# A state's two decays behind the relus of an expert step, on ScalarE's queue

## The chip, the cores and the metric

The kernel runs on one core of a Trainium2 chip. The metric is device microseconds for one execution; three executions of the kernel before gave 1407.28, 1407.61 and 1408.67 us, the median is 1407.61 us.

## What is computed

Eight batches of 750 tokens of 256 channels go through three parts. Pairs of tokens are normalised and projected (375 rows of 256). A state space mixer adds, for each of 32 states and 256 channels, a scan along the 375 rows. Eight gated experts (256 to 1024 to 256, relu) add to that.

```python
h = relu(layernorm(x.reshape(B, T // 2, 512))  @ W.T + b)
# mixer
u, delta, BC = split(layernorm(h) @ W_in.T); u = conv4(u); delta = softplus(delta)
state = state * exp(delta * A) + B_n * u     # a scan over T, for each of 32 states n
y = sum over n of state * C_n
h = h + (y + u * D) @ W_out.T
# experts
w = p * (p > 0.5), p = sigmoid(layernorm(h) @ Wg + bg)
h = h + sum over e of w[e] * (relu(xn @ W1[e] + b1[e]) @ W2[e] + b2[e])
```

(gamma and beta scale and shift the normalised pairs ahead of the product with W and are left out here; xn is layernorm(h).)

## The kernel before

Each engine has its own program, written out by hand, and semaphores tie them together. The heart is `phase`, which each engine has: **stage f** of it runs the 64 expert steps of batch f (8 experts times 8 slices of 128 hidden units) and, woven between them, the mixer of batch f+1, six expert steps ahead of itself. There are eight stages, 0 to 7. Batch 0's mixer runs in a prologue with the loading and splitting of the expert weights (the first 226 us), and stage 7 has no mixer beside it. Stages 1 to 4 are two turns of a loop over a pair of stages; the others are written out.

**An expert step s** is this. TensorE multiplies x by a slice of W1 into one of two PSUM banks Z (`first`, L597, six float16 matmuls, since both x and the weights are split in a high and a low half). ScalarE's `relu` reads Z twice: to float32 (L828) and to float16 (L830). GpSimd's `low` subtracts the two (L1359) and so makes the low half of the hidden rows. TensorE's `second` multiplies the rows of step s-3 by a slice of W2 into O (L611, nine matmuls). It waits for `low` of that step, so GpSimd has about three steps for it. After the eighth slice ScalarE's `evacuate` copies O out with the gate as its scale (L839, three pieces, two steps into the next expert), and GpSimd's `gather` adds these to the sum (L1370).

**A state n** of the mixer takes: two decays exp(delta * A_n) on ScalarE (L809, one for each half of the channels, into one of three buffers), the row of B_n and the row of C_n, each spread over 128 partitions by a DMA of SyncE's queue (L371), and on VectorE for each half `drive` (L1150), `scan` (L1161) and `weigh` (L1174). GpSimd then adds the result to y (L1347). `at_state(n)` spreads the 32 states over 60 steps: state n's decays are due in step at_state(n)-1, its addition in at_state(n)+2. These times t count a batch's own mixer steps; the expert step beside them is s = t - 6. A decay waits until the scan of state n-3 has freed its buffer, a scan waits for its decay, `weigh` writes into one of four buffers, and GpSimd's addition stands in its queue ahead of the `low` of the same step.

Beside the states each engine has chores of the mixer in fixed steps: TensorE projects the next tokens (L435, t = 23, 27, 32), the rows, u and delta (t = 45 to 52) and the mixer's output (L505, t = 58 and 59, the first after all 32 additions to y). ScalarE moves each result out of the PSUM bank C (L702 tokens, L767 the second part of the mixer's output), in the same step. VectorE adds it to the residual (L1093), then makes statistics and the next rows, and in state 15 adds a bias row to the new tokens (L985, `token_sum`). L780 is a small exp of the gates.

**ScalarE's order in a step before** is: the chores `behind` and `ahead`, then `decays`, then the two relus, then an evacuation where one is due. In `phase`, `timeline` names the batches whose mixer has a part in step s.

Of the kernel before, what the change touches and what calls it, by code (L numbers as in the profile page):

```python
# [80 lines left out]
def at_state(n):  # L81
    return AT_STATE + (n * STATE_STEPS) // NS
# [11 lines left out]
def behind_first(s):  # L94

    return s + TURN - 64 - max(LATE - s // 8, 0)


def timeline(f, s, left):

    parts = [(0, f, s + TURN, False)] if s + TURN < POST else []
    if isinstance(f, int) and f == 0:
        parts += [(1, 1, t, True) for t in range(behind_first(s - 1) + 1, behind_first(s) + 1)]
    elif left:
        parts.append((1, f + 1, s + TURN - 64, left > 1))
    if left > 1 and s + TURN >= 128 - EARLY:
        parts.append((2, f + 2, s + TURN - 128, False))
    return parts
# [28 lines left out]
def build(nc, x, x_t, tok_w, tok_b, chan, win, wout, bg, w1, w2, b2, out):  # L137
    with ExitStack() as ctx:
# [139 lines left out]
        def lows_done(eng, upto):  # L278

            by_vector = sum(n < upto for n in BY_VECTOR)  # L280
            if upto - by_vector > 0:
                eng.wait_ge(S["wlo_done"], 2 * (upto - by_vector))
            if by_vector > 0:
                eng.wait_ge(S["wlo_vector"], by_vector)
# [137 lines left out]
        def _(pe):  # L422
# [206 lines left out]
            def phase(f, par, left, old):  # L629

                for s in range(STEPS):
                    for _, b, t, more in timeline(f, s, left):
                        chore(b, t)
                        if more:
                            chore_ahead(b + 1, t)
                    first(f, par, s)
                    seconds(f, s, old)
                release()
# [54 lines left out]
        def _(act):  # L693
# [99 lines left out]
            def decays(b, s):  # L793

                for n in range(NS):
                    if s == at_state(n) - 1:
                        if n == 0:
                            if isinstance(b, int) and b == 0:
                                act.wait_ge(S["a_ready_neg"], 1)
                                act.wait_ge(S["a_cleared"], 1)  # L800
                                act.wait_ge(S["delta_first"], 1)
                            else:
                                act.wait_ge(S["delta_ready"], b + 1)
                        for h in range(DH):
                            if n == 0 and h == 1 and isinstance(b, int) and b == 0:
                                act.wait_ge(S["delta_ready"], 1)
                            if n >= DR or not (isinstance(b, int) and b == 0):
                                act.wait_ge(S["scan_done"], 2 * (NS * b + n - DR) + h + 1)
                            fn(decay[:, n % DR, h, 1:T], dl[:, h, 1:T], ACT.Exp,  # L809
                               scale=a_s[:, h, n:n + 1]).then_inc(S["decay_ready"], 1)  # L810

            def mixer(b, s, more, par):
                behind(b, s, par)
                if more:
                    ahead(b + 1, s, 1 - par)
                decays(b, s)

            def next_gates(b):
                act.wait_ge(S["evac_done"], NT * E * b + 1)
# [3 lines left out]
            def relu(f, s):  # L823
                e, j = s // HJ, s % HJ
                act.wait_ge(S["z_ready"], STEPS * f + s + 1)
                act.wait_ge(S["lo_done"], STEPS * f + s + 1)
                args = dict(bias=hb_s[:, e, j:j + 1], scale=zs[:, e:e + 1])
                fn(h32[:, s % HR, :], Z[:, s % ZR, 0:T], ACT.Relu, **args)  # L828
                act.wait_ge(S["mm2_done"], STEPS * f + s + 1)
                fn(hp[0][:, s % HR, 0:T], Z[:, s % ZR, 0:T], ACT.Relu, **args).then_inc(S["relu_done"], 1)  # L830

            def evacuate(f, e):

                act.wait_ge(S["mm2_done"], STEPS * f + HJ * (e + 1) + HR)
                act.wait_ge(S["gcur_ready"], f + 1)
                for t in range(NT):
                    b, cols = rows(t)
                    act.wait_ge(S["acc_done"], NT * (E * f + e) + t + 1)
                    fn(tmp[:, t, :], O[0:P, b, cols], ACT.Copy,  # L839
                       scale=gcur[:, t, e:e + 1]).then_inc(S["evac_done"], 1)  # L840

            def experts(f, s, old):
                relu(f, s)
                if s == LAG - 1 and old:
                    evacuate(f - 1, E - 1)
                if s % HJ == LAG - 1 and s > HJ:
                    evacuate(f, s // HJ - 1)

            def square_weights(t):

                e, kind = TENSORS[t]
                hi = (w1p if kind == 0 else w2p)[0][:, e, :, :].rearrange("p a b -> p (a b)")
                act.wait_ge(raw_in[SLOT[t]], 16 * SLOT[:t + 1].count(SLOT[t]))
                if e >= E - 2:

                    lows_done(act, max(n for n in range(2 * E) if SLOT[n] == 2 + 2 * kind) + 1)

                fn(hi, raw[SLOT[t]], ACT.Square, accum_out=ssq[:, kind, e:e + 1]).then_inc(S["sq_done"], 1)
# [7 lines left out]
            def weight_high(t):  # L866
                e, kind = TENSORS[t]
                hi = (w1p if kind == 0 else w2p)[0][:, e, :, :].rearrange("p a b -> p (a b)")
                act.wait_ge(S["scale_done"], t + 1)
                fn(hi, raw[SLOT[t]], ACT.Copy, scale=s_w[:, kind, e:e + 1]).then_inc(S["whi_ready"], 1)  # L870

            def scale_weights(t):
                if t in BY_VECTOR:
                    return
                e, kind = TENSORS[t]
                r = raw[SLOT[t]]
                act.wait_ge(S["whi_ready"], t + 1)
                fn(r, r, ACT.Copy, scale=s_w[:, kind, e:e + 1]).then_inc(S["ws_ready"], 1)
# [8 lines left out]
            def prepare(s):  # L887

                for t in range(1, 2 * E):
                    if t in AT_LOAD and s == AT_LOAD[t]:  # L890
                        load_weights(t)
                    if s == at_tensor(t) and t > 1:
                        square_weights(t)
                    if s == at_tensor(t) + TO_TOTAL:
                        total_out(t)
                    if s == at_tensor(t) + TO_HIGH:
                        weight_high(t)
                    if s == at_tensor(t) + TO_COPY:
                        scale_weights(t)
# [16 lines left out]
            for t in range(-EARLY, TURN):  # L916
                if t == AT_T2[0]:
                    lows_done(act, 2 * E)
                mixer(0, t, True, 0)
                if 64 - EARLY <= t <= 64 + behind_first(-1):  # L920
                    mixer(1, t - 64, True, 1)
                if t == 0:
                    weight_high(0)
                    square_weights(1)
                    scale_weights(0)
                prepare(t)
                if t == 4:
                    act.wait_ge(S["bias_psum"], 1)
                    fn(ssr[:, 2, :], total_b, ACT.Copy, scale=WCAP ** -2,
                       bias=1e-30).then_inc(S["bias_total"], 1)  # L930
# [3 lines left out]
            def phase(f, par, left, old):  # L934
                for s in range(STEPS):
                    for ahead_by, b, t, more in timeline(f, s, left):
                        mixer(b, t, more, (ahead_by % 2) ^ par)
                    experts(f, s, old)

            phase(0, 0, 2, False)  # L940
            with act.Fori(1, NB - 3, 2) as i:
                phase(i, 1, 2, True)
                phase(i + 1, 0, 2, True)
# [570 lines left out]
```

## Time and profile before

| what | us |
|---|---|
| three executions, median | 1407.61 |
| the profiled execution, its own time | 1409.29 |
| its span, first to last instruction | 1407.4 |
| TensorE busy | 1260.6 |
| VectorE busy | 1109.6 |
| ScalarE busy | 1096.8 |
| GpSimd busy | 1076.2 |

The granted TensorE clock was 0.949 of full speed over the whole span, and 1.00 in the stretches of the stages quoted below. The span is 1.9 us shorter than the execution's own time. Busy shares are means over a prologue, eight stages and a tail with different limits, so the rows below are read stage by stage. Names are the program's: `fa` is one large tile that holds the hidden rows in both precisions, the sums and half of the split x; `hs` holds the weighed states; `V` is the PSUM tensor of u and the driven states.

### The profile page before, as it was taken

The page shows a single profiled execution, that of the slowest core. Times are in us where ns is not written, and L with a number is a line of the kernel's source. Part 1 is how long each engine was busy: PE and PEld are TensorE (multiplying, and loading weights), DVE is VectorE, ACT ScalarE, POOL GpSimd, SP SyncE. Part 2 cuts the span into 40 slices and gives each one's busy share as a digit, 9 for nine tenths or more (in the row PEclk, how much of TensorE's full clock was granted, in tenths as well). Part 3 has the DMA queues.
Part 4 walks back from the last instruction along what each step waited for, and adds up shares of the span by engine and source line. Part 5 has one row for each costly group of instructions (what it writes and reads, how often), then busy time and mean ns, then how long its engine had stood idle before and what let it go on. Part 6 is the DMA issues. An engine that isn't in the chain of part 4 may idle for free. (4 is left out here: it accounts for less than half of the span.)

```text
span 1407.4 us, 27487 instructions
## 1 busy us (share of the span) xinstructions
PE 1260.6 (90%) x8572; PEld 906.1 (64%) x8572; DVE 1109.6 (79%) x1975; ACT 1096.8 (78%) x2021; POOL 1076.2 (76%) x1054
## 2 busy tenths in 40 slices
PE   6456566989999999999899998999999999999997
PEld 4234334667767676767677776777676776777775
DVE  3787769999899989997999799998999799920000
ACT  2786856778878888788888887888888888966674
POOL 1365555978788878897899888887888789975554
PEclk8657677999999999999999999999999999999999
DMA  8475523433243424432443244342434244400000
GB/s 262 115 241 146 165 59 93 114 94 99 73 118 94 106 67 116 101 100 59 117 128 89 75 100 119 86 104 68 112 102 99 56 105 109 105 1 12 1 1 12
DMA packets 99000, 134.57 MB, mean 96 GB/s; under 512 B 9700, under 2 KB 96167, under 8 KB 98846
## 3 DMA queue, kind: packets, MB, share of 16 engines
q1 hardware_dynamic: 92286, 122.23, 33.8%
q10 hardware_dynamic: 6560, 10.49, 2.3%
q8 instruction: 72, 1.18, 0.3%
q14 instruction: 82, 0.67, 0.2%
HBM read 128.84 MB, written 3.84 MB: 94 GB/s over the span
## 5 line engine op out<-in xcount | busy, mean ns | idle before, releaser
L611 PE MATMUL O<-w_hi,fa 128*128 128x256 f16 x3072 | 576.7, 273 | 36.0 <-POOL fa L1359 35.2
L1359 POOL TENSOR_TENSOR fa<-fa 128x375 f16<-128x375 f32 x512 | 448.5, 889 | 119.9 <-ACT fa L830 118.6
L1161 DVE TENSOR_TENSOR_SCAN V<-decay,V 128x375 f32<-128x375 f32 x492 | 457.7, 930 | 32.5 <-ACT decay L809 32.0
L828 ACT ACTIVATE fa<-Z,hb_s,zs 128x375 f32<-128x375 f32 x512 | 344.3, 672 | 150.2 <-PE Z L597 149.3
L1347 POOL TENSOR_TENSOR y<-y,hs 128x750 f32<-128x750 f32 x224 | 369.7, 1650 | 86.9 <-DVE hs L1174 86.9
L611 PE MATMUL O<-w_lo,fa 128*128 128x256 f16 x1536 | 418.5, 272 | 0.0
L611 PEld LDWEIGHTS O<-w_hi,fa 128*128 128x128 f16 x3072 | 300.4, 98 | 112.3 <-POOL fa L1359 55.4
L830 ACT ACTIVATE fa<-Z,hb_s,zs 128x375 f16<-128x375 f32 x512 | 345.0, 674 | 2.4 <-PE O L611 2.4
L809 ACT ACTIVATE decay<-dl,chan_s 128x374 f32<-128x374 f32 x512 | 284.0, 614 | 6.8 <-DVE V L1161 6.0
L1150 DVE TENSOR_TENSOR V<-brow,V 128x375 f32<-128x375 f32 x512 | 268.8, 525 | 16.6 <-DMA brow<-bc_kept 16.6
L1174 DVE TENSOR_TENSOR hs<-crow,V 128x375 f32<-128x375 f32 x492 | 262.5, 534 | 2.0 <-DMA crow<-bc_kept 1.5
L597 PE MATMUL Z<-fa,w_hi 128*128 128x375 f16 x1024 | 246.5, 323 | 4.2 <-issue 4.2
L597 PE MATMUL Z<-x2a,w_hi 128*128 128x375 f16 x1024 | 248.7, 325 | 1.1 <-ACT fa L830 0.6
L611 PEld LDWEIGHTS O<-w_lo,fa 128*128 128x128 f16 x1536 | 149.7, 97 | 36.5
L597 PE MATMUL Z<-x2a,w_lo 128*128 128x375 f16 x512 | 166.4, 325 | 0.0
L597 PE MATMUL Z<-fa,w_lo 128*128 128x375 f16 x512 | 165.3, 323 | 0.0
L1370 POOL TENSOR_TENSOR fa<-fa 125x256 f32<-125x256 f32 x192 | 144.4, 780 | 2.3 <-ACT fa L839 2.3
L584 PE MATMUL Z<-hs,ident 128*128 128x375 f32 x128 | 76.4, 740 | 67.7 <-DVE hs L1174 37.1
L597 PEld LDWEIGHTS Z<-fa,w_hi 128*128 128x128 f16 x1024 | 99.5, 98 | 54.4 <-issue 10.3
L597 PEld LDWEIGHTS Z<-x2a,w_hi 128*128 128x128 f16 x1024 | 99.9, 99 | 52.9 <-issue 7.4
L584 PEld LDWEIGHTS Z<-hs,ident 128*128 128x128 f32 x128 | 32.3, 277 | 95.9 <-DVE hs L1174 34.0
L839 ACT ACTIVATE fa<-O,gcur 125x256 f32<-125x256 f32 x192 | 76.9, 482 | 2.7 <-PE O L611 2.7
(172 smaller groups left out, 1034.6 us busy)
## 6 DMA issues: line engine op xcount, KB each, us to landing
brow<-bc_kept SPq DMA_DIRECT2D x256, 187.5 KB, 3.1
crow<-bc_kept SPq DMA_DIRECT2D x256, 187.5 KB, 3.1
x_tok<-in_x SPq DMA_DIRECT2D x42, 125.0 KB
xu<-in_x_t SPq DMA_DIRECT2D x21, 250.0 KB, 3.4
fa<-in_w ACTq DMA_DIRECT2D x4, 1024.0 KB, 5.7
w_hi<-in_w ACTq DMA_DIRECT2D x3, 1024.0 KB, 5.2
w_lo<-in_w ACTq DMA_DIRECT2D x3, 1024.0 KB, 5.6
out<-fa SPq DMA_DIRECT2D x8, 375.0 KB
```

The source lines that it names most:

```text
L584: last = mm(y_sum[:, h, :], ident[:, :], hs[:, n % SL, h, :], start=(n == 0), stop=(n == NS - 1))
L597: last = mm(Z[:, s % ZR, 0:T], w1p[wp][:, e, k, j * 128:(j + 1) * 128], x2[par][xp][:, k, :], start=(n == 1), stop=(n == 3 * DH))
L611: last = mm(O[:, b, cols], hp[hq][:, s % HR, t * P:t * P + 128], w2p[wp][:, e, j, :], start=(j == 0 and n == 0 and t != 1), stop=(j == HJ ...
L809: fn(decay[:, n % DR, h, 1:T], dl[:, h, 1:T], ACT.Exp, scale=a_s[:, h, n:n + 1]).then_inc(S["decay_ready"], 1)
L828: fn(h32[:, s % HR, :], Z[:, s % ZR, 0:T], ACT.Relu, **args)
L830: fn(hp[0][:, s % HR, 0:T], Z[:, s % ZR, 0:T], ACT.Relu, **args).then_inc(S["relu_done"], 1)
L1150: v.tensor_tensor(drv[:, h, :], brow[:, n % 2, :], u[:, h, :], ALU.mult).then_inc(S["driven"], 1)
L1161: v.tensor_tensor_scan(kept, decay[:, n % DR, h, :], drv[:, h, :], 0.0, ALU.mult, ALU.add).then_inc(S["scan_done"], 1)
L1174: v.tensor_tensor(hs[:, n % SL, h, :], crow[:, n % 2, :], drv[:, h, :], ALU.mult).then_inc(S["weighed"], 1)
L1347: g.tensor_tensor(y[:, :, :], y[:, :, :], hs[:, n % SL, :, :], ALU.add).then_inc(S["y_added"], 1)
L1359: g.tensor_tensor(hp[1][:, s % HR, 0:T], h32[:, s % HR, :], hp[0][:, s % HR, 0:T], ALU.subtract).then_inc(S["lo_done"], 1)
L1370: g.tensor_tensor(acc[:, t, :], acc[:, t, :], tmp[:, t, :], ALU.add).then_inc(S["acc_done"], 1)
```

## The change

In `mixer`, ScalarE's program loses its last call, `decays(b, s)`. In the prologue the call stands right behind each `mixer` call, so nothing moves there. In `phase` it stands behind `experts(f, s, old)`, that is, behind the two relus of the step and behind the evacuation where there is one.

```diff
             def mixer(b, s, more, par):
                 behind(b, s, par)
                 if more:
                     ahead(b + 1, s, 1 - par)
-                decays(b, s)
...
                 mixer(0, t, True, 0)
+                decays(0, t)
                 if 64 - EARLY <= t <= 64 + behind_first(-1):
                     mixer(1, t - 64, True, 1)
+                    decays(1, t - 64)
...
                     for ahead_by, b, t, more in timeline(f, s, left):
                         mixer(b, t, more, (ahead_by % 2) ^ par)
                     experts(f, s, old)
+                    for _, b, t, more in timeline(f, s, left):
+                        decays(b, t)
```

No instruction is added or taken away, and the queues of TensorE, VectorE, GpSimd and SyncE stand as they did. Two places of ScalarE's queue show the move. The first is in the first stage of the loop's pair, at t = 23 (s = 17): L702 takes the new tokens out, the decays are those of state 15, and the relus are those of steps 17 and 18. L808 and L825 rows set a register for a wait. Before:

```order
L702 ACTIVATE h<-C,xrs 125x256
L808 ISA
L809 ACTIVATE decay<-dl,chan_s 128x374
L808 REGISTER_ALU
L809 ACTIVATE decay<-dl,chan_s 128x374
L825 REGISTER_ALU
L828 ACTIVATE fa<-Z,hb_s,zs 128x375
L830 ACTIVATE fa<-Z,hb_s,zs 128x375
```

and in the changed kernel, whose lines in this part count one less:

```order
L702 ACTIVATE h<-C,xrs 125x256
L824 REGISTER_ALU
L827 ACTIVATE fa<-Z,hb_s,zs 128x375
L829 ACTIVATE fa<-Z,hb_s,zs 128x375
L808 ISA
L809 ACTIVATE decay<-dl,chan_s 128x374
L808 REGISTER_ALU
L809 ACTIVATE decay<-dl,chan_s 128x374
```

The decays of state 15 have moved behind the relus of step 17, still ahead of those of step 18. The second place is at s = 2 of the same stage (t = 8, state 7), where an evacuation is due as well. Before:

```order
L780 ACTIVATE ssq<-ssq 125x24
L808 ISA
L809 ACTIVATE decay<-dl,chan_s 128x374
L808 REGISTER_ALU
L809 ACTIVATE decay<-dl,chan_s 128x374
L825 REGISTER_ALU
L828 ACTIVATE fa<-Z,hb_s,zs 128x375
L830 ACTIVATE fa<-Z,hb_s,zs 128x375
L834 ISA
L838 ISA
L839 ACTIVATE fa<-O,gcur 125x256
```

and in the changed kernel:

```order
L829 ACTIVATE fa<-Z,hb_s,zs 128x375
L833 ISA
L837 ISA
L838 ACTIVATE fa<-O,gcur 125x256
L837 REGISTER_ALU
L838 ACTIVATE fa<-O,gcur 125x256
L837 REGISTER_ALU
L838 ACTIVATE fa<-O,gcur 125x256
L808 ISA
L809 ACTIVATE decay<-dl,chan_s 128x374
L808 REGISTER_ALU
L809 ACTIVATE decay<-dl,chan_s 128x374
```

Here the decays have moved behind two relus and three pieces of the evacuation. Of a stage's 32 states four, those with t = 0, 8, 32 and 40, are due in such a step.

## Rows read from the trace of the kernel before

**Rows 1.** Busy time of the engines, stretch of stage 4; us, busy (xinstructions)
```profile
832.00:983.00 151.00, 145.01 (x1049) 106.09 (x1049) 140.41 (x248) 124.59 (x243) 129.50 (x127) 1.00 0.39 96
```
**Rows 2.** Who waited for whom in stage 4: us in total, times, longest
```profile
POOL y L1347 <- DVE hs L1174: 12.9, 15, 2.5
...
POOL fa L1359 <- ACT fa L830: 8.6, 7, 3.1
PE O L611 <- POOL fa L1359: 5.8, 6, 1.4
DVE h L1093 <- ACT xh L767: 5.4, 1, 5.4
...
DVE V L1161 <- ACT decay L809: 2.7, 2, 1.5
```
**Rows 3.** TensorE in order of time, its last two stalls of stage 4
```profile
870.40 0.28 PE L611 MATMUL O<-w_hi,fa 128*128 128x256 f16 x1 [0.74 <-POOL fa L1359]
...
909.08 0.28 PE L611 MATMUL O<-w_hi,fa 128*128 128x256 f16 x1 [1.26 <-POOL fa L1359]
```
**Rows 4.** GpSimd, its last idle time ahead of the stall at 909.08
```profile
897.02 1.78 POOL L1347 TENSOR_TENSOR y<-y,hs 128x750 f32<-128x750 f32 x1 [1.04 <-DVE hs L1174]
```
**Rows 5.** ScalarE in order of time, steps 17 to 20 of stage 4
```profile
873.83 1.09 ACT L809 ACTIVATE decay<-dl,chan_s 128x374 f32<-128x374 f32 x2
...
878.40 1.12 ACT L809 ACTIVATE decay<-dl,chan_s 128x374 f32<-128x374 f32 x2
879.40 0.68 ACT L828 ACTIVATE fa<-Z,hb_s,zs 128x375 f32<-128x375 f32 x1
...
880.50 1.12 ACT L809 ACTIVATE decay<-dl,chan_s 128x374 f32<-128x374 f32 x2
```
**Rows 6.** TensorE, last matmul of `first` of step 17 in stage 4
```profile
873.92 0.32 PE L597 MATMUL Z<-x2a,w_lo 128*128 128x375 f16 x1
```
**Rows 7.** VectorE in order of time, state 15 in stage 4
```profile
875.50 0.93 DVE L1161 TENSOR_TENSOR_SCAN V<-decay,V 128x375 f32<-128x375 f32 x1
...
876.78 3.75 DVE L985 TENSOR_TENSOR h<-h,tokb_r 125x256 f32<-125x256 f32 x1
```
**Rows 8.** GpSimd in order of time, the same stretch
```profile
876.00 1.71 POOL L1359 TENSOR_TENSOR fa<-fa 128x375 f16<-128x375 f32 x2
877.67 1.78 POOL L1347 TENSOR_TENSOR y<-y,hs 128x750 f32<-128x750 f32 x1
879.40 0.85 POOL L1359 TENSOR_TENSOR fa<-fa 128x375 f16<-128x375 f32 x1
880.71 0.91 POOL L1359 TENSOR_TENSOR fa<-fa 128x375 f16<-128x375 f32 x1 [0.46 <-ACT fa L830]
```
**Rows 9.** ScalarE, last decays of stage 4 (state 31)
```profile
944.40 1.17 ACT L809 ACTIVATE decay<-dl,chan_s 128x374 f32<-128x374 f32 x2
```
**Rows 10.** VectorE, the first scan and the last weighing of state 31
```profile
945.18 0.94 DVE L1161 TENSOR_TENSOR_SCAN V<-decay,V 128x375 f32<-128x375 f32 x1
...
947.89 0.55 DVE L1174 TENSOR_TENSOR hs<-crow,V 128x375 f32<-128x375 f32 x1
```
**Rows 11.** GpSimd, the last addition to y in stage 4
```profile
950.92 1.51 POOL L1347 TENSOR_TENSOR y<-y,hs 128x750 f32<-128x750 f32 x1
```
**Rows 12.** TensorE, the mixer's output behind it
```profile
952.78 1.89 PE L505 MATMUL C<-wout_s,y 128*125 128x256 f32 x8
```
**Rows 13.** ScalarE in order of time, step 2 of stage 3
```profile
691.09 1.10 ACT L809 ACTIVATE decay<-dl,chan_s 128x374 f32<-128x374 f32 x2
...
694.25 0.69 ACT L828 ACTIVATE fa<-Z,hb_s,zs 128x375 f32<-128x375 f32 x1
```
**Rows 14.** VectorE, first scan of state 7 in stage 3, and L985 of that stage
```profile
692.46 0.93 DVE L1161 TENSOR_TENSOR_SCAN V<-decay,V 128x375 f32<-128x375 f32 x1
...
727.89 0.41 DVE L985 TENSOR_TENSOR h<-h,tokb_r 125x256 f32<-125x256 f32 x1
```
**Rows 15.** TensorE in stage 3, its one stall for GpSimd
```profile
721.51 0.28 PE L611 MATMUL O<-w_hi,fa 128*128 128x256 f16 x1 [0.34 <-POOL fa L1359]
```

## The prediction

> **What bounds the kernel now.** I read the busy times by stretch first, then the list of who waited for whom, then the engines in order of time. In the stretch of stage 4, 151.00 us long, TensorE is busy 145.01 us, VectorE 140.41, GpSimd 129.50 and ScalarE 124.59 [rows 1]. So TensorE sets the pace, with some 6 us of idle time to gain or add to, and VectorE is close behind. TensorE's idle time is 5.8 us, six waits, all for `low` on GpSimd [rows 2]. The last two are 0.74 us at 870.40 and 1.26 us at 909.08, and from there to the end of the stage it does not stall again [rows 3].
>
> Why is `low` late? GpSimd works in order, and an addition to y stands ahead of the `low` of its step. GpSimd waited 12.9 us in this stage for VectorE's weighed states, 15 times [rows 2]. The last such wait ahead of the stall at 909.08 ended at 897.02 [rows 4], and the time between shows no gap on GpSimd. So the stall follows from VectorE: it hands over its state at 897, GpSimd works off a queue of 12 us, TensorE goes on at 909. VectorE in turn waits 5.4 us, once, until ScalarE hands over the mixer's output, and 2.7 us for decays, at the stage's end [rows 2]; it is busy nearly all the time between. The loop is closed by TensorE, whose work after 909 gives that output. The loop is VectorE, GpSimd, TensorE, and stages 1, 2, 4 and 5 repeat it within some tenths.
>
> ScalarE is in this loop in only one way: a decay that comes later than VectorE wants it. Its relus are not: GpSimd waits for them 8.6 us a stage [rows 2], but none of these waits lies between 897.02 and 909.08 [rows 4].
>
> **The change, part by part.** Nothing is added. Each pair of decays trades places with a pair of relus.
>
> *Relus earlier.* A pair of decays takes 1.00 us (878.40 to 879.40) and a pair of relus 1.10 us (879.40 to 880.50) [rows 5]. A relu pair behind decays can come up to 1.00 us earlier, if its Z is ready. What is that worth on the path? Nothing by the rows above, since TensorE's late `low`s stand behind additions that wait for VectorE. Bounds: nothing, and the whole 5.8 us of a stage's waits; I take nothing, by [rows 4].
>
> *Decays later.* They come 1.10 us later, more where ScalarE had been early. For state 15: the last matmul of step 17 ends at 873.92 + 0.32 = 874.24 [rows 6]. The relus run from there to 875.34, and the decays, now at 873.83 [rows 5], start at 875.34, 1.51 us later. From the start of a pair of decays that VectorE waits for to its scan takes 945.18 - 944.40 = 0.78 us [rows 9, 10]. So the scan comes at 876.12 where it stood at 875.50 [rows 7]: **0.62 us late**. That VectorE is late elsewhere in the middle of stages 1, 2, 4 and 5 I don't expect: read in the same way, the other decays up to state 28, also the four behind an evacuation, still come ahead of the scans that need them.
>
> *What VectorE does next.* Behind that scan stands L985, which adds two tensors of SBUF. It took 3.75 us, 876.78 to 880.53 [rows 7], where the same instruction took 0.41 us in stage 3 [rows 14]. GpSimd was busy without a gap until 879.40 + 0.85 = 880.25 and then idle 0.46 us until a relu was there [rows 8]. L985 ended 0.28 us into this gap: it seems to wait for GpSimd to pause. With the change the relus of step 19 no longer stand behind decays at 878.40 [rows 5]; they end near 879.6, so that `low` of step 19 follows at once. GpSimd's pause then comes 0.85 us later, at 881.10, and L985 ends at 881.38, **0.85 us late**. The 0.62 us of its later start disappears in this wait. I take 0.85 us, with 0.62 and 0.85 as the ends if it goes on waiting. All of it reaches 897 and so the stall at 909.08. For four stages (1, 2, 4, 5): 4 x 0.85 = 3.4 us.
>
> *Stage 3.* Here TensorE starts late behind the loop's turn and VectorE is less behind: its scan of state 7 at 692.46 stands 1.37 us behind the start of its decays at 691.09 [rows 13, 14]. State 7 is one of the four with an evacuation. The evacuation now ends at 694.25 [rows 13] and can end at most 1.00 us earlier, so the decays start between 693.25 and 694.25, and the scan comes, 0.78 us behind, at 694.03 to 695.03: 1.6 to 2.6 us late. TensorE stalled for GpSimd at 721.51 already [rows 15], so it passes on. I take the middle, 2.1 us.
>
> *The end of a stage.* Decays 29 to 31 are waited for before, and come 1.1 to 1.9 us later. The last addition to y ran from 950.92 to 952.43 and TensorE took y up at 952.78 [rows 11, 12], a margin of 0.35 us. The weighed state for it was there at 947.89 + 0.55 = 948.44 [rows 10] and so comes at 950.3 at most, still ahead of 950.92. VectorE's own lateness is covered by the 5.4 us that it waits next [rows 2]. If that cover and margin went, each stage would lose about 0.5 us more, 3 us in all. I take nothing.
>
> *Prologue, stages 0, 6 and 7.* In the prologue no instruction moves. In stage 0 L985 is bounded by GpSimd work that does not move. In stage 6 decays are waited for, but states wait behind GpSimd's queue for some microseconds. Stage 7 has no decays. I take nothing for all four.
>
> **The sum**: 3.4 + 2.1 = 5.5 us. The profiled execution's 1409.29 us become 1414.8 (its span, 1407.4, becomes 1412.9). The median of the runs stands 1.7 us below the profiled execution, so the forecast for it is **1413.1 us**, 0.4% slower.
>
> **The port, by the row and by the rule.** In the row L985 meets three borders between GpSimd's instructions, at 876.86 (the middle of the pair), 877.67 and 879.40, and gets in at none [rows 7, 8]. The Trainium skill (SBUF — State Buffer, "SBUF: two separate sides") says that a VectorE instruction with two SBUF inputs and a GpSimd instruction share a port pair as an exclusive lock held for one instruction, whoever starts first. By that rule L985 would wait only for the instruction that it meets. This trace does not agree at 876.78 and does at 727.89.
>
> **Rivals.**
> 1. *L985 gets in (faster).* With its later start L985 arrives at 877.40, 0.27 us ahead of the border at 877.67 [rows 8], no longer 0.08 us ahead of one. If it gets in there, as in stage 3 [rows 14], it ends near 878.0, 2.5 us earlier than before. The stall at 909.08 goes, 1.26 us in each of four stages [rows 3], and more cannot be had, since the stalls up to 870.40 lie ahead of it. 4 x 1.26 = 5.0 us less, 2.1 more in stage 3: 1407.6 - 2.9 = **1404.7 us**. For it: stage 3's row. Against: three missed borders in one row. This is also what the page's rule would give. Chance 0.28.
> 2. *The lateness is absorbed (no change).* GpSimd or VectorE finds room between 881 and 897, where GpSimd still waits for VectorE, and what is left is stage 3 in part: 0 to 2.1 us, **1408.7 us**. For it: a relu that comes earlier also drains GpSimd's queue earlier. Against: no gap on GpSimd ahead of the stall. Chance 0.27.
> 3. *Stage 3 loses L985's luck too.* Its 0.41 us [rows 14] become 3.75, and nearly all of the 3.3 us reaches TensorE, on top of the forecast and of what stage 3's delay of 0.85 adds: 1413.1 + 4.1 = **1417.2 us**. Chance 0.15, and the forecast proper has 0.30.
>
> **How the numbers follow.** The likeliest case is the forecast, 1413.1; its own range by the bounds (0.62 to 0.85 a stage, 1.6 to 2.6 in stage 3, up to 0.5 a stage at the ends) is 1411.7 to 1416. The range for 8 in 10 takes in most of rival 1 and rival 3: 1403.8 to 1417.3. A measurement of this kernel can tell about 0.2%, 2.8 us, from no change. Faster by more than that: rival 1 with most of its chance, 0.24. Within: rival 2 and the weaker part of rival 1, 0.32. Slower: 0.44.
>
> **What would show it.** In the profile after: the decays of state 15 start some 1.5 us later beside the first stall-free step; L985's rows in stages 1, 2, 4 and 5 are near 4 us and end just behind a pause of GpSimd (forecast) or below 1 us (rival 1); the stall near 909 has grown from 1.26 to about 2.1 us or is gone; TensorE in stage 3 stalls near 721.51 by 2 us more; VectorE's waits for decays grow above 2.7 us a stage while GpSimd's waits for relus shrink from 8.6. The prediction is wrong if TensorE stalls for `low` behind relus, if it waits ahead of L505, or if the stalls up to 870.40 change by more than some tenths.

## The result and the profile after

The changed kernel took 1415.61 us, the median of five executions (1414.58 to 1415.91), against 1407.61 for the kernel before. The ratio is 1.0052 (95% interval 1.0037 to 1.0066): 7.3 us slower (5.2 to 9.3 by the interval), where 5.5 were forecast. The profiled execution took 1414.58 us, its span is 1412.7 (1407.4 before), so the two profiled executions differ by 5.3 us, near the lower end of that interval.

I compare the kernels by the length of a stage, from TensorE's first `first` matmul of a stage to that of the next. The scatter can be seen from the kernel before run again (the control in the table further down): at most 0.25 us for a stage, 0.4 for the four stages 1, 2, 4 and 5 together. That is one repetition; differences of a few tenths are read with care.

| stage | 0 | 1 | 2 | 3 | 4 | 5 | 6 |
|---|---|---|---|---|---|---|---|
| before | 156.76 | 150.70 | 153.84 | 145.50 | 151.16 | 150.52 | 136.78 |
| after | 156.62 | 150.84 | 154.34 | 150.26 | 151.03 | 150.81 | 137.19 |

So the time did not come from where the sum had most of it. Stages 1, 2, 4 and 5 lost 0.8 us together (3.4 forecast), with stage 4 by itself 0.13 shorter, and stage 3 lost 4.8 (2.1 forecast). The busy times by stretch say the same: stage 3, then stage 4, before and after (TensorE, its weight loads, VectorE, ScalarE, GpSimd):

```profile
686.40:832.10 145.70, 143.83 (x1050) 106.48 (x1047) 134.19 (x245) 124.68 (x243) 127.12 (x125) 1.00 0.39 97
```
```profile
686.40:836.60 150.20, 144.52 (x1049) 106.22 (x1046) 136.77 (x243) 125.19 (x242) 126.91 (x124) 1.00 0.38 94
836.60:987.60 151.00, 144.90 (x1049) 106.27 (x1049) 140.11 (x249) 125.26 (x242) 129.60 (x127) 1.00 0.36 96
```

Stage 4 is as [rows 1]. In stage 3 VectorE is busy 2.6 us more, though it has no more to do.

**Stage 4 after.** Who waited for whom, to be read beside [rows 2]:

```profile
POOL y L1350 <- DVE hs L1177: 14.0, 16, 2.8
...
POOL fa L1362 <- ACT fa L829: 7.4, 8, 2.1
PE O L611 <- POOL fa L1362: 6.0, 7, 1.2
DVE V L1164 <- ACT decay L809: 5.1, 4, 2.3
...
DVE h L1096 <- ACT xh L767: 3.6, 1, 3.6
```

VectorE waits for decays 5.1 us in place of 2.7, and for the mixer's output 3.6 in place of 5.4: what it loses at the stage's end, the next wait gives back. GpSimd waits less for relus, 7.4 us in place of 8.6, and TensorE's waits for `low` are no shorter, 6.0 in place of 5.8. TensorE's last stalls in order of time, beside [rows 3]:

```profile
874.92 0.28 PE L611 MATMUL O<-w_hi,fa 128*128 128x256 f16 x1 [0.74 <-POOL fa L1362]
```
```profile
896.44 0.28 PE L611 MATMUL O<-w_hi,fa 128*128 128x256 f16 x1 [0.41 <-POOL fa L1362]
913.86 0.28 PE L611 MATMUL O<-w_hi,fa 128*128 128x256 f16 x1 [1.25 <-POOL fa L1362]
```

The stall of 0.74 us at 870.40 is at 874.92 now. I use the 4.52 us between them to lay the two stages on each other. The stall at 909.08 would be at 913.60 and is at 913.86, with the same length: 0.26 us later. The stall of 0.41 us at 896.44 is new. (Over the whole stage even the 0.26 us are made up: an earlier stall, 1.42 us at 862.60 before, is 1.17 at 867.11.) Why 0.26 and not 0.85? ScalarE first, step 17, beside [rows 5]:

```profile
878.80 0.66 ACT L827 ACTIVATE fa<-Z,hb_s,zs 128x375 f32<-128x375 f32 x1 [0.35 <-PE Z L597]
879.37 0.66 ACT L829 ACTIVATE fa<-Z,hb_s,zs 128x375 f16<-128x375 f32 x1
879.91 1.10 ACT L809 ACTIVATE decay<-dl,chan_s 128x374 f32<-128x374 f32 x2
```

Then VectorE, beside [rows 7], and GpSimd, beside [rows 8]:

```profile
880.62 0.94 DVE L1164 TENSOR_TENSOR_SCAN V<-decay,V 128x375 f32<-128x375 f32 x1 [0.52 <-ACT decay L809]
881.47 0.53 DVE L1153 TENSOR_TENSOR V<-brow,V 128x375 f32<-128x375 f32 x1
881.90 3.99 DVE L988 TENSOR_TENSOR h<-h,tokb_r 125x256 f32<-125x256 f32 x1
885.82 0.54 DVE L1177 TENSOR_TENSOR hs<-crow,V 128x375 f32<-128x375 f32 x1
886.27 0.28 DVE L993 TENSOR_SCALAR h<-h 125x256 f32<-125x256 f32 x1
886.48 0.93 DVE L1164 TENSOR_TENSOR_SCAN V<-decay,V 128x375 f32<-128x375 f32 x1
```
```profile
883.92 1.70 POOL L1362 TENSOR_TENSOR fa<-fa 128x375 f16<-128x375 f32 x2
888.37 1.51 POOL L1350 TENSOR_TENSOR y<-y,hs 128x750 f32<-128x750 f32 x1 [2.75 <-DVE hs L1177]
```
```profile
901.82 1.78 POOL L1350 TENSOR_TENSOR y<-y,hs 128x750 f32<-128x750 f32 x1 [1.05 <-DVE hs L1177]
```

L988 is L985 of the kernel before. The scan of state 15 comes at 880.62 - 4.52 = 876.10 on the clock of before, 0.60 us late, and L988 starts as late. It ends at 885.89, and 880.53 + 4.52 = 885.05, so its end is 0.84 us late; that much was forecast. It again ends 0.27 us into GpSimd's pause, which begins at 885.62. What was not forecast stands behind it: L993 takes 0.28 us. Before, the same instruction ran beside a `low` of GpSimd, from 880.71 to 881.62, and took 0.86:

```profile
880.91 0.86 DVE L990 TENSOR_SCALAR h<-h 125x256 f32<-125x256 f32 x1
881.68 0.93 DVE L1161 TENSOR_TENSOR_SCAN V<-decay,V 128x375 f32<-128x375 f32 x1
```

Now GpSimd is idle there. So the scan behind it comes at 886.48 where it would be at 881.68 + 4.52 = 886.20, only 0.28 us late, and the handover of [rows 4] at 901.82 where it would be at 901.54, again 0.28 late.

**Stage 3 after.** TensorE's stalls for `low`, in place of the single 0.34 us of [rows 15]:

```profile
716.25 0.28 PE L611 MATMUL O<-w_hi,fa 128*128 128x256 f16 x1 [1.12 <-POOL fa L1362]
721.20 0.28 PE L611 MATMUL O<-w_hi,fa 128*128 128x256 f16 x1 [0.90 <-POOL fa L1362]
724.06 0.28 PE L611 MATMUL O<-w_hi,fa 128*128 128x256 f16 x1 [0.74 <-POOL fa L1362]
```
```profile
745.58 0.28 PE L611 MATMUL O<-w_hi,fa 128*128 128x256 f16 x1 [0.42 <-POOL fa L1362]
763.02 0.28 PE L611 MATMUL O<-w_hi,fa 128*128 128x256 f16 x1 [1.25 <-POOL fa L1362]
```

They sum to 4.4 us, and all five stand in stage 4 as well, within 0.7 us of the same places (1.17, 0.90, 0.74, 0.41 and 1.25 us there). Before, stage 3 had been 5.66 us shorter than stage 4, with 0.34 us of such stalls against 5.8; now it runs much like the others and is 0.77 us shorter. VectorE in stage 3, state 7 and L988, beside [rows 14]:

```profile
694.50 0.94 DVE L1164 TENSOR_TENSOR_SCAN V<-decay,V 128x375 f32<-128x375 f32 x1 [2.15 <-ACT decay L809]
```
```profile
731.04 4.00 DVE L988 TENSOR_TENSOR h<-h,tokb_r 125x256 f32<-125x256 f32 x1
```

The stage begins at 685.21, before it began at 685.27. The scan of state 7 stands 9.29 us behind that; before, 692.46 - 685.27 = 7.19. It is 2.10 us late, as forecast. But L988, 0.41 us in this stage before, takes 4.00. That is what the third rival said, here on top of the forecast's wait for state 7.

### The profile page after: what moved, and what is told of

It is laid out like the page before. It is cut to its first block and busy times, and to the rows that moved or that the text cites. A ratio compares the mean times of both kernels' runs of the same rounds, so it can differ in the third digit from the quotient of the medians.

```text
span 1412.7 us, 27487 instructions
## 1 busy us (share of the span) xinstructions
PE 1259.7 (89%) x8572; PEld 905.9 (64%) x8572; DVE 1111.5 (79%) x1975; ACT 1099.9 (78%) x2021; POOL 1076.8 (76%) x1054
## 5 line engine op out<-in xcount | busy, mean ns | idle before, releaser
L1350 POOL TENSOR_TENSOR y<-y,hs 128x750 f32<-128x750 f32 x224 | 373.8, 1669 | 99.6 <-DVE hs L1177 99.4
```

Source lines behind the costliest of these rows:

```text
L1350: g.tensor_tensor(y[:, :, :], y[:, :, :], hs[:, n % SL, :, :], ALU.add).then_inc(S["y_added"], 1)
```

## The experiments

Theory at first: the loss is state 7 (stage 3) and state 15 (L985 in each stage), and nothing else. Rivals: the earlier relus cost by themselves; the ends of the stages cost; L985 only shields or only loses time.

Most kernels differ from the changed one in which states' decays stand behind the relus:

```diff
-            def decays(b, s):
+            def decays(b, s, front):
...
-                    if s == at_state(n) - 1:
+                    if s == at_state(n) - 1 and front == (n in (7,)):
...
                     ahead(b + 1, s, 1 - par)
+                decays(b, s, True)
...
-                        decays(b, t)
+                        decays(b, t, False)
```

(7,) is the set in front; `n not in (...)` is used where the set behind is the smaller one. In these kernels L985 is L989. L985 runs three times a stage, for three parts of the tokens; "L985" without more is the first of them, the one in state 15. All lengths in us; "1, 2, 4, 5" is the sum of four stages, "0, 6" of two.

| kernel | median | ratio to before, 95% | 1, 2, 4, 5 | 3 | 0, 6 | L985 in 3 | in 4 |
|---|---|---|---|---|---|---|---|
| before | 1407.61 | | 606.22 | 145.50 | 293.54 | 0.41 | 3.75 |
| after | 1415.61 | 1.0052 (1.0037 to 1.0066) | 607.02 | 150.26 | 293.81 | 4.00 | 3.99 |
| control, before again | 1411.99 | 0.9999 (0.9991 to 1.0008) | 606.62 | 145.46 | 293.49 | 0.41 | 3.77 |
| A: 7 in front | 1413.94 | 1.0026 (1.0013 to 1.0039) | 607.62 | 147.95 | 293.93 | 4.00 | 3.99 |
| B: 15 in front | 1414.52 | 1.0029 (1.0015 to 1.0042) | 607.25 | 149.97 | 293.89 | 4.61 | 4.61 |
| C: 7, 15 in front | 1413.48 | 1.0020 (1.0006 to 1.0033) | 607.19 | 148.00 | 293.87 | 4.61 | 4.62 |
| D: only 7, 15 behind | 1416.37 | 1.0042 (1.0025 to 1.0059) | 607.46 | 149.55 | 293.66 | 3.14 | 3.16 |
| E: only 28 to 31 behind | 1411.62 | 1.0000 (0.9991 to 1.0010) | 606.73 | 145.46 | 293.35 | 0.41 | 3.74 |
| F: only 7 behind | 1414.42 | 1.0037 (1.0024 to 1.0051) | 606.90 | 149.40 | 293.62 | 3.75 | 3.75 |
| G: only 0 to 6, 8 to 14 behind | 1411.15 | 1.0008 (0.9998 to 1.0019) | 606.29 | 147.64 | 293.57 | 3.76 | 3.77 |
| H: before, no first L985 | 1404.06 | 0.9945 (0.9930 to 0.9959) | 601.02 | 146.11 | 289.80 | none | none |
| I: after, no first L985 | 1411.32 | 0.9999 (0.9989 to 1.0008) | 603.84 | 149.82 | 293.09 | none | none |
| K: before, L985 in state 16 | 1402.90 | 0.9957 (0.9943 to 0.9971) | 599.06 | 145.50 | 292.91 | 0.42 | 0.42 |
| L: after, L985 in state 16 | 1421.60 | 1.0095 (1.0080 to 1.0109) | 612.82 | 151.41 | 293.31 | 4.89 | 4.89 |

Each ratio is to the kernel before run beside it, whose median was between 1407.6 and 1411.6, so kernels are compared by ratios and by stage lengths, not by medians. Stage lengths are from one profiled execution each. In the four stages B, C, E and F, in which state 15 is in time, are 0.5 to 1.0 us above the kernel before.

**A, B and C: part of the move undone.**

> The changed kernel with state 7's decays alone put back in front of the step's relus and evacuation. Theory (two places: state 7 in stage 3, and state 15 with L985 in every stage with a next batch): VectorE's 2.15 us wait for state 7's decays in stage 3 goes, L985 stays near 4.0 us in all of stages 1 to 5, TensorE's stalls in stage 3 shrink from 4.4 to about 2 us: 1413.2 us, 2.4 below the change. Rival (the whole move counts, as relus that come earlier shift GpSimd's pauses): within 1 us of the change, 1415.6. Rival (the end of a stage, states 28 to 31): 1415.6.

> The changed kernel with state 15's decays alone put back in front. Theory: L985 is back at 3.75 us in stages 1, 2, 4 and 5, as it meets GpSimd as before; in stage 3 it gets in at 0.4 us if it needs only state 15's place, while the 2.15 us for state 7 stay: stage 3 loses 2.4 us instead of 4.6, the others nothing: about 1412.5 us. Rivals as in the run before: 1415.6.

> The changed kernel with the decays of states 7 and 15 back in front, 30 of 32 states still behind. Theory: all of the loss goes, within 1 us of the kernel before, 1408. Rival (the whole move counts): 1413 to 1415.6. Rival (end of a stage): 1415.6, as states 28 to 31 stay behind.

State 7 back in front (A) takes 2.3 us off stage 3, 150.26 to 147.95, and nothing off the others. State 15 back in front (B) takes nothing off: VectorE no longer waits 0.52 us, but L985 then takes 4.61 us and ends at the same place. With both in front (C) stage 3 stays 2.5 us longer than before, so "7 and 15, and nothing else" fell here. The row for it, VectorE in stage 3 of C:

```profile
730.40 4.61 DVE L989 TENSOR_TENSOR h<-h,tokb_r 125x256 f32<-125x256 f32 x1
```

State 7 is on time, state 15 too, and L985 still does not get in. The four stages are 1.0 us longer than before though neither state is late, so the 0.8 us of the changed kernel there cannot be put down to state 15.

**D, E, F and G: part of the move done alone.**

> The kernel before with the decays of states 7 and 15 alone put behind. Theory: all of the loss is there, 1415 us within 1 us. Rival (the whole move counts) and rival (end of a stage): below 1410.

> The kernel before with the decays of the last four states, 28 to 31, alone put behind. Theory: VectorE's waits for decays at the end of a stage grow from 2.7 to 4.5 us, its wait for the mixer's output shrinks from 5.4 to 3.6, and the time stays that of the kernel before within 1 us. Rival (the end of a stage costs): 3 us more.

> The kernel before, with the two decays of state 7 alone behind the relus and the evacuation. Theory: the two costs of stage 3 add up. State 7's wait alone costs stage 3 some 2.3 us (the changed kernel's stage 3 of 150.26 less the 147.95 that it had with state 7 back in front), so the stage takes 147.8 us if L985 still gets in with 0.4 us, and about 150 if the later VectorE now misses, since the decays before L985 are then read at other times. The other stages stay within 0.2 us. 1409 to 1412 us in all against 1407.6 (or 1 to 5 us over the kernel before in the same job). Rival: stage 3's cost needs state 15 or the earlier relus too; then stage 3 stays at 145.5 to 146.

> The kernel before, with the decays of states 0 to 6 and 8 to 14 behind the relus, and all others in front. Neither state 7 nor 15 is late here, yet all relus ahead of L985 come earlier. Theory: what made L985 miss in stage 3 with states 7 and 15 in front (4.61 us there, 0.41 before) lies in the first half: then L985 takes 3.4 us or more in stage 3 and the stage some 148.0 us, the others within 0.3 us of before: about 2.5 us more in all. Rival: it is the relu pair of step 19, which stood behind the decays of state 16 and so gave GpSimd its pause; that pair is where it was here, so that L985 keeps 0.41 us in stage 3 and 3.75 us elsewhere, and the time is that of the kernel before, within 1 us.

D comes near the whole loss: 4.1 us in stage 3, 1.2 in the four others, with L985 at 3.14 to 3.16 us, 0.6 less than before, since it starts later and GpSimd's pause is where it was. E settles the end of a stage: VectorE waits 4.6 us for the last decays there in place of 2.7, and no stage is longer. F with state 7 alone costs stage 3 3.9 us, of which VectorE's wait is 2.27:

```profile
695.93 0.94 DVE L1165 TENSOR_TENSOR_SCAN V<-decay,V 128x375 f32<-128x375 f32 x1 [2.27 <-ACT decay L809]
```

The rest is L985, 3.75 us in stage 3. G shows that rest by itself: no decay comes late, the four stages are as before (+0.07), and stage 3 takes 147.64, 2.1 us more, with L985 at 3.76. The same stretch of VectorE and GpSimd in G and, of GpSimd, in the kernel before:

```profile
729.36 3.76 DVE L989 TENSOR_TENSOR h<-h,tokb_r 125x256 f32<-125x256 f32 x1
```
```profile
728.59 1.72 POOL L1363 TENSOR_TENSOR fa<-fa 128x375 f16<-128x375 f32 x2
730.25 1.79 POOL L1351 TENSOR_TENSOR y<-y,hs 128x750 f32<-128x750 f32 x1
731.99 0.85 POOL L1363 TENSOR_TENSOR fa<-fa 128x375 f16<-128x375 f32 x1
733.31 0.91 POOL L1363 TENSOR_TENSOR fa<-fa 128x375 f16<-128x375 f32 x1 [0.47 <-ACT fa L830]
```
```profile
727.12 1.89 POOL L1359 TENSOR_TENSOR fa<-fa 128x375 f16<-128x375 f32 x2
728.97 1.83 POOL L1347 TENSOR_TENSOR y<-y,hs 128x750 f32<-128x750 f32 x1
```

In both kernels L985 starts 0.77 us behind the start of GpSimd's pair (729.36 - 728.59 and 727.89 - 727.12). In one it waits through the pair, an addition and a third `low`, in the other it gets in at the pair's middle, and the pair takes 1.89 us in place of 1.72. Its start does not decide this: in the control it starts 0.76 us behind the pair in stage 3 (727.67 and 726.91) and in stage 4 (876.74 and 875.98) alike, and takes 0.41 us in the one and 3.77 in the other. Stage 3 of the kernel before, of the control and of E gets it in each time, which does not look like chance from run to run either. What decides it the traces do not show. G's rival, that this needs the relus of step 19 to move, is refuted by its 3.76. Of the total, G's 2.2 us more from stage 0's start to the end agree with the theory, while its ratio, 1.0008, is not told apart from no change.

**H and I: without the first L985 of batches 1 to 7**, whose first 125 rows so lack the bias row.

```diff
+                if j == 0 and not (isinstance(b, int) and b == 0):
+                    dve.sem_inc(S["tok_summed"], 1)
+                    return
                 v.tensor_tensor(h0[par][:, j, :], h0[par][:, j, :], tokb_r[:, :], ALU.add).then_inc(S["tok_summed"], 1)
```

> The kernel before without the first of the three L985 of a batch, in batches 1 to 7. This leaves a part of the computation out: the first 125 rows of each of these batches lack their bias row. Theory (L985 waits for a pause of GpSimd, and the wait reaches TensorE at the last stall of a stage): the stall of 1.26 us near step 29 goes in stages 1, 2, 4 and 5, and the two small ones before it: 5 to 6 us below the kernel before. Rival (L985's time is hidden, or GpSimd is the bound there anyway): within 1 us of it.

> The changed kernel without the same L985 (the same part is left out). Theory: what the change costs is then the wait for state 7 in stage 3 alone, as state 15's 0.5 us fall into the room that L985 gave: 2 us above the run without L985 before. Rival (the whole move costs through other places): 4 us or more above it.

> The kernel before, unchanged, for a second profile of it. If L985's 0.41 us in stage 3 belongs to that order of instructions, it is there again, with 145.5 us for the stage. If it was luck (a race of some 10 ns for a border between two GpSimd instructions), L985 can take 3.75 us there, TensorE stalls some 1.5 to 2 us more in stage 3, and the span is near 1409. The time is that of the kernel before within 1 us either way.

The instruction costs the kernel before 1.3 us in each of the four stages and nothing in stage 3, where it had got in (the stage is 0.6 us longer without it, which was not followed up). Between H and I stage 3 differs by 3.7 us and the four others by 0.7 each. That state 15's wait of 0.52 us reaches TensorE there, since no wait for GpSimd's pause swallows it, would account for most of the 0.7; it is argued and not shown. The 2 us that the theory expected between H and I were too few. So the parts of stage 3 do not simply add: with L985 gone from both kernels 3.7 of its 4.8 us are still there, of which the traces show 2.3 as longer stalls in the middle of the stage and 0.8 as a longer last stall. Another 3.3 us lie in stages 0 and 6 (in stage 0 TensorE waits 1.85 us for a DMA of `xu` in I and not in H), and part of the spans' difference lies ahead of stage 0; why was not followed up.

**K and L: L985 one state later.** They change one number of the table that places VectorE's chores, in the kernel before (K) and in the changed one (L).

```diff
-TOK_SUM, H_STATS, H_ROWS = (15, 17, 20), (16, 18, 21), (18, 20, 23)
+TOK_SUM, H_STATS, H_ROWS = (16, 17, 20), (16, 18, 21), (18, 20, 23)
```

> The kernel before with L985 for the first 125 rows one state later on VectorE (state 16 in place of 15), so about 4 us later, behind GpSimd's pause. Theory: VectorE loses 3.3 us a stage only because L985 meets a GpSimd that is busy without a pause; at another place, where GpSimd pauses or waits, it takes 1.2 us or less, TensorE's stall of 1.26 us of stages 1, 2, 4 and 5 shrinks below 0.6, and the kernel takes 3 to 8 us less than before (the one without L985 took 7.7 less). Rival: it meets GpSimd's next busy run, takes over 3 us again, and the time is as before or longer.

> The changed kernel with L985 for the first 125 rows one state later. Theory: if L985 is short there too, what is left of the change is state 7's wait in stage 3 and state 15's 0.5 us in each stage, as between the two kernels without that instruction (0.5 to 0.8 us in stages 1, 2 and 5, 3.7 in stage 3): 5 to 7 us over the kernel before with the same edit. Rival: L985 is long in one of the two kernels and short in the other, and the difference is under 3 us or over 9.

In K, L985 comes when GpSimd is idle. Stage 4, VectorE and GpSimd:

```profile
877.66 0.42 DVE L985 TENSOR_TENSOR h<-h,tokb_r 125x256 f32<-125x256 f32 x1
```
```profile
876.64 0.85 POOL L1359 TENSOR_TENSOR fa<-fa 128x375 f16<-128x375 f32 x1
877.96 0.91 POOL L1359 TENSOR_TENSOR fa<-fa 128x375 f16<-128x375 f32 x1 [0.47 <-ACT fa L830]
```

TensorE's last stall in the middle of the stage, 1.26 us before, is gone:

```profile
859.84 0.28 PE L611 MATMUL O<-w_hi,fa 128*128 128x256 f16 x1 [1.28 <-POOL fa L1359]
864.79 0.28 PE L611 MATMUL O<-w_hi,fa 128*128 128x256 f16 x1 [0.90 <-POOL fa L1359]
867.65 0.28 PE L611 MATMUL O<-w_hi,fa 128*128 128x256 f16 x1 [0.74 <-POOL fa L1359]
```

The four stages take 7.2 us less, and K beats both kernels: 0.43% less time than the kernel before. The wait of 3.3 us saved is not all of it: in these stages K is 2.0 us below H, which leaves the instruction out. Where that comes from is open. In L, the same edit in the changed kernel, the pause is somewhere else. VectorE waits 0.52 us for state 15 and 0.74 for state 16, L985 comes at 890.32, and GpSimd has work without a pause until 894.93:

```profile
889.04 0.94 DVE L1164 TENSOR_TENSOR_SCAN V<-decay,V 128x375 f32<-128x375 f32 x1 [0.74 <-ACT decay L809]
889.89 0.53 DVE L1153 TENSOR_TENSOR V<-brow,V 128x375 f32<-128x375 f32 x1
890.32 4.89 DVE L988 TENSOR_TENSOR h<-h,tokb_r 125x256 f32<-125x256 f32 x1
```
```profile
891.16 0.92 POOL L1362 TENSOR_TENSOR fa<-fa 128x375 f16<-128x375 f32 x1
892.02 2.11 POOL L1373 TENSOR_TENSOR fa<-fa 125x256 f32<-125x256 f32 x3
894.07 0.86 POOL L1362 TENSOR_TENSOR fa<-fa 128x375 f16<-128x375 f32 x1
```

L's rival was right: long in one kernel and short in the other. Beside K the same change of ScalarE's order costs 1.0095 / 0.9957 = 1.014, 1.4% or 19 us, and beside the kernel before 0.5%.

## Why the prediction was right, and where it was not

The total and the sign were right: 1415.61 us is 2.5 above the forecast, decays come late, and the earlier relus gain nothing. But two terms of the sum were wrong, in opposite directions (3.4 us forecast and 0.8 measured, 2.1 and 4.8), and that they made up for each other is luck.

- **Relus earlier.** Nothing was forecast on TensorE's path, and G, with half of the relus earlier and no late decay, has the four stages at +0.07 us. In stage 3 it was not nothing, by way of L985 (below). A, B and C, with more relus earlier, have the four stages at 1.0 to 1.4 us more than before, so for the four stages "nothing" is shown only to within about 1 us.
- **State 15.** Its scan comes 0.60 us late (0.62 forecast), and L985 ends 0.84 us late (0.85 forecast) for the reason given, GpSimd's pause: in D, where L985 starts as late but the pause has not moved, it ends no later. The step that failed is "all of it reaches 897": 0.28 us reached it, because L990, which I had not priced, shrank from 0.86 to 0.28 us beside an idle GpSimd. The term of 3.4 us measured 0.8, within what kernels without a late state 15 show. B shows from the other side that state 15 costs nothing as long as L985 waits behind it. The sign that the forecast named, a stall grown to 2.1 us near 909, did not come: it stayed 1.25, and 0.41 us came as a new stall at 896.44.
- **State 7.** The scan is 2.10 us late, as the middle of the bounds said. Undone in A it is worth 2.3 us, done in F over G 149.40 - 147.64 = 1.8. This term held.
- **L985 in stage 3.** The forecast let it keep its 0.41 us; the third rival, with a chance of 0.15, had it lose them. It did. The rival charged 3.3 us and 0.8 of further delay; G measured 2.1 and C 2.5. What failed was to give this a chance of 0.15 only: by G and F the moved decays of states 0 to 6 and 8 to 14, or of state 7 alone, are each enough, and of the kernels with moved decays only E, whose moves lie behind L985 in the stage, kept the 0.41. Four stages with 3.75 us against one with 0.41, and no reason in the trace for the one, should have counted for more.
- **Stage 3's sum** by these: 2.1 (G) and 1.8 (F over G) make 3.9, which is F's own loss and no second proof; D, with state 15 too, has 4.05 and after has 4.76. The last 0.7 us between D and after is not assigned, and I over H, 3.7 us without any L985, says that the split depends on what else is in the stage. One reading, not tested: the delays together take most of the 5.66 us by which stage 3 was ahead of the others, and once that is gone there is little more to lose.
- **End of a stage.** Nothing was forecast, and E shows nothing, with VectorE's waits there 1.9 us longer.
- **Rival 1**, that L985 gets in at a border by coming later, was wrong at a shift of 0.6 us. K, where L985 comes in GpSimd's pause, is another case; there it does take 0.42 us. The prediction weighed this rival by two rows of L985 only; the other two L985 of every stage, which get in at their first border (last section), spoke for it and were left out. It had capped the gain at the 1.26 us stall; K gained 1.8 a stage.
- **Rival 2**, no change, is excluded by the interval of the ratio. Yet its reason, room between 881 and 897, is what absorbed two thirds of state 15's lateness.

Not settled: what decides at GpSimd's border whether L985 gets in, why the first L985 of a stage mostly does not while the two others do, and why the move of the first half of the states, which leaves the starts relative to each other within 0.01 us, turns it.

## What to carry to other kernels

Where a VectorE instruction takes many times its usual length beside a busy GpSimd, look whether it ends just behind GpSimd's next pause. Where it did here, shifting its start was worth nothing (D) and placing it in the pause was worth 3.3 us of its own time (K). Look for it with the durations of one line over all stages (0.41 here, 3.75 there), and try to move that instruction before reordering another engine: one number in a table gave 0.43% here, and the same number in the changed kernel lost 0.4% more. When a late start is followed to the end of a wait, price also the next instructions, which then run beside another neighbour.

## What the runs showed of the hardware

L985 adds two SBUF tensors of 125x256 float32 and takes 0.42 us beside an idle GpSimd (K). For the first L985 of a stage, beside a busy one, the end did not depend on the start: in stage 4 it took 3.75 us (before), 3.16 (D, 0.6 us later start), 4.62 (C, pause 0.85 us later), 3.99 (after, both) and 4.89 (L), and ended each time 0.27 to 0.29 us behind the beginning of GpSimd's first idle time, having met two to five borders between instructions. The second and the third L985 of the same stages did not wait so long beside a GpSimd just as busy. Stage 4 of the kernel before, VectorE and GpSimd:

```profile
888.63 0.46 DVE L985 TENSOR_TENSOR h<-h,tokb_r 125x256 f32<-125x256 f32 x1
902.48 1.12 DVE L985 TENSOR_TENSOR h<-h,tokb_r 125x256 f32<-125x256 f32 x1
```
```profile
887.97 0.85 POOL L1359 TENSOR_TENSOR fa<-fa 128x375 f16<-128x375 f32 x1
888.77 1.96 POOL L1347 TENSOR_TENSOR y<-y,hs 128x750 f32<-128x750 f32 x1
902.36 2.01 POOL L1359 TENSOR_TENSOR fa<-fa 128x375 f16<-128x375 f32 x2
```

Each got in at the first border that it met and ended 0.28 us behind it, as these two do in stages 1 to 5 of every kernel here (0.27 to 0.28, for the second of K 0.33 to 0.34); the GpSimd instruction there is the longer for it (1.96 us, where additions to y take 1.51 to 1.78). The Trainium skill (SBUF — State Buffer, "SBUF: two separate sides") has the two engines share a port pair by a lock held for one instruction; by that rule none of these waits would be longer than the one GpSimd instruction that it meets, at most 1.8 us here. The first L985 with 3.16 to 4.89 us is against it, and the measurement decides for these rows. The two later ones of the stage agree with it, and so does the first in stage 3 of the kernel before, its control and E, 0.41 us each. L990 with one SBUF input was also stretched beside GpSimd, 0.86 us and in D 1.01 against 0.28 beside an idle one.
